# One row-moving copy of P*V's sums goes from ScalarE to VectorE, tile 4's transposition goes behind tile 6's maximum, and V's products are cut in two halves

### What is the reference?

```python
h = _layernorm(x, ln1_g, ln1_b)                    # x: 2 x 1024 x 256
x = _attention(h, h, sa_wq, sa_wk, sa_wv, sa_wo, sa_bo) + x

def _attention(xq, xkv, wq, wk, wv, wo, bo):
    q, k, v = ...                                  # 16 heads of 64 each
    attn = softmax(einsum('bihd,bjhd->bhij', q, k) * 64 ** -0.5)
    out = einsum('bhij,bjhd->bihd', attn, v).reshape(B, S, D_ATTN)
    return out @ wo + bo
```

### What does the change do?

- Of the two copies of P*V's sums that move rows to the other half of OTF, VectorE makes the second one (`bring_up`), behind tile 3's transposition of the next head. ScalarE makes the first one, then waits for VectorE's, and makes the third. The number of ScalarE's copies that the others wait for (`gathered`) goes from three to two per head.
- Tile 4's transposition, which came directly behind tile 3's, comes behind tile 6's maximum, before tile 5's.
- From head 2 on, `project_v` of tile 1 is cut in two: its first 128 rows are made before tile 1's scores, the other 128 after them as before. The wait on `a_op` moves with the first half.

```diff
         def gathered(h):
-            return h + 1 + 2 * summed(h)
+            return h + 1 + summed(h)
...
-            def project_v(u, i, bank):
-                if i == 0:
+            def project_v(u, i, bank, parts=(0, 1)):
+                if i == 0 and 0 in parts:
                     pe.wait_ge(p_wv, u + 1)
-                for j in range(2):
+                for j in parts:
                     for c, (l, r) in enumerate(TERMS):
...
-                last.then_inc(s_v, 1)
+                if 1 in parts:
+                    last.then_inc(s_v, 1)
...
-                        elif t == 1:
-                            pe.wait_ge(a_op, 4 * (h - 2) + 3)
-                        project_v(u, i, W[:, bank, :])
+                        project_v(u, i, W[:, bank, :], (1,) if h > 1 and t == 1 else (0, 1))
                     for g, n, bank in [] if t == 7 and early(h) else PROJ_AT.get((h, t), []):
...
                         project(g, n, W[:, bank, :])
+                    if t == 0 and h > 1 and (h, 1) in V_AT:
+                        u, i, bank = V_AT[h, 1]
+                        pe.wait_ge(a_op, 4 * (h - 2) + 3)
+                        project_v(u, i, W[:, bank, :], (0,))
...
-                    for to, of, col in ((DH, 0, 0), (0, DH, 2 * P)):
-                        nc.scalar.copy(OTF[to:to + DH, BANK:2 * BANK].rearrange("p (a n) -> p a n", a=4),
-                                       W[of:of + DH, :, col:col + P]).then_inc(a_ot, 1)
+                    nc.scalar.copy(OTF[DH:P, BANK:2 * BANK].rearrange("p (a n) -> p a n", a=4), W[0:DH, :, 0:P]).then_inc(a_ot, 1)
+                    act.wait_ge(d_ot, summed(h))
                     nc.scalar.copy(OTF[:, 0:BANK].rearrange("p (t a i) -> p a t i", a=4, i=Q),
                                    W[:, :, P:2 * P].rearrange("p a (t i) -> p a t i", i=Q)).then_inc(a_ot, 1)
...
+            def bring_up(h):
+
+                dve.wait_ge(s_pv, 8 * (h + 1))
+                dve.wait_ge(s_op, 4 * h)
+                V.tensor_copy(OTF[0:DH, BANK:2 * BANK].rearrange("p (a n) -> p a n", a=4), W[DH:P, :, 2 * P:3 * P]).then_inc(d_ot, 1)
...
-                    if t > 0 and not (t == 3 and h > 0 or t == 5 and summing):
+                    if t > 0 and not (t == 3 and h > 0 or t in (5, 6) and summing):
                         turn(*divmod(NT * h + t - 1, NT))
                     if t == LAST_BURST and summing:
-                        turn(h, t)
+                        bring_up(h - 1)
+                    if t == 6 and summing:
+                        turn(h, 4)
+                        turn(h, 5)
...
             for j in range(4):
                 split_m(0, j, SCB[j])
+            bring_up(HS - 1)
             ca_sub(0)
```

More of the change, by code:

```diff
@@ L160, in build_block @@
         s_sc = sem("s_sc"); d_max = sem("d_max"); a_exp = sem("a_exp"); d_tr = sem("d_tr"); d_rd = sem("d_rd")
-        s_pv = sem("s_pv"); a_ot = sem("a_ot"); p_ot = sem("p_ot"); s_op = sem("s_op"); a_op = sem("a_op")
+        s_pv = sem("s_pv"); a_ot = sem("a_ot"); d_ot = sem("d_ot"); p_ot = sem("p_ot"); s_op = sem("s_op"); a_op = sem("a_op")
         s_wt = sem("s_wt"); a_wt = sem("a_wt"); s_m = sem("s_m"); a_m = sem("a_m"); d_m = sem("d_m")
```

### Where does the old version spend its time?

One profiled execution on the slowest core, in us unless ns is written; L12 is line 12 of the kernel. 1 busy time (PEld: TensorE's weight loads), 2 busy tenths in 40 slices (PEclk: granted clock), 3 DMA queues, 4 the chain that ended last, 5 costly groups with the idle time before them and its releaser, 6 DMA issues.

```text
span 1020.2 us, 29707 instructions
## 1 busy us (share of the span) xinstructions
PE 965.8 (95%) x12770; PEld 745.1 (73%) x12770; DVE 801.1 (79%) x915; ACT 641.7 (63%) x1177; POOL 432.3 (42%) x405
## 2 busy tenths in 40 slices
PE   7999999999989999999999999988999999999997
PEld 6666776677766777667776667665688889888887
DVE  4688888889989877889888799998958898554433
ACT  4757766777767666777677777776754554443322
POOL 5114654555553344656545455442442355700000
PEclk9999999999999999999999999999999999999999
DMA  8695456476364644563564653674200001100000
GB/s 183 179 198 132 112 102 129 100 141 130 71 135 76 144 109 101 117 134 95 103 138 100 141 120 70 126 190 92 69 32 12 1 21 43 42 1 21 22 17 26
DMA packets 178115, 96.28 MB, mean 94 GB/s; under 512 B 141120, under 2 KB 158016, under 8 KB 177600
## 3 DMA queue, kind: packets, MB, share of 16 engines
q1 hardware_dynamic: 177984, 94.38, 42.6%
HBM read 56.60 MB, written 12.58 MB: 68 GB/s over the span
## 4 chain that ended last, share of the span: by engine, by line
PE 55%; issue 17%; POOL 11%; ACT 9%; DVE 7%; DMA 0%; SPq 0%; ACTq 0%; DVEq 0%; POOLq 0%
PE W L690 16%; PE SC L770 8%; PE SC L661 8%; PE W L780 4%; PE W L627 4%; PE W L637 3%; ACT f_raw L1064 3%; PE W L949 3%; POOL X L515 3%; POOL QKT L461 3%; PE SC L758 2%; ACT PR L1035 2%; PE W L703 2%; DVE nmax L1271 2%; ACT OTF L1050 1%
## 5 line engine op out<-in xcount | busy, mean ns | idle before, releaser
L1035 ACT ACTIVATE PR<-SC,nmax 128x1024 f32<-128x1024 f32 x256 | 285.9, 1117 | 161.5 <-DVE nmax L1271 158.0
L1271 DVE TENSOR_REDUCE nmax<-SC 128x1 f32<-128x1024 f32 x256 | 305.3, 1207 | 88.2 <-PE SC L661 85.3
L1276 DVE STREAM_TRANSPOSE PR<-PR 128x1024 f32<-128x1024 f32 x256 | 314.4, 1234 | 10.8 <-ACT PR L1035 1.1
L690 PE MATMUL W<-PR,V 32*64 32x256 f32 x8192 | 242.7, 381 | 4.7 <-ACT QKF L1009 2.4
L515 POOL TENSOR_TENSOR X<-f_raw,X 128x512 f32<-128x512 f32 x128 | 161.8, 1289 | 181.6 <-ACT f_raw L1064 181.6
L661 PE MATMUL SC<-QKT 64*128 64x512 f32 x768 | 227.1, 418 | 6.9 <-ACT PR L1035 6.9
L661 PE MATMUL SC<-QKS 64*128 64x512 f32 x768 | 226.9, 417 | 6.0 <-ACT PR L1035 6.0
L690 PEld LDWEIGHTS W<-PR,V 32*64 32x64 f32 x8192 | 188.4, 133 | 53.5 <-issue 28.8
L661 PEld LDWEIGHTS SC<-QKT 64*128 64x128 f32 x768 | 130.2, 185 | 40.5 <-ACT PR L1035 16.6
L661 PEld LDWEIGHTS SC<-QKS 64*128 64x128 f32 x768 | 130.2, 185 | 39.9 <-ACT PR L1035 18.9
L503 POOL TENSOR_TENSOR OTF<-OTF 128x512 f32<-128x512 f32 x25 | 32.3, 1291 | 169.1 <-ACT OTF L1052 169.1
(11 more groups left out here) (138 smaller groups left out, 1647.4 us busy)
## 6 DMA issues: line engine op xcount, KB each, us to landing
V<-scratch_v SPq DMA_DIRECT2D x128, 256.0 KB, 4.9
QKS<-QKT SPq DMA_DIRECT2D x96, 256.0 KB, 3.8
scratch_v<-VST SPq DMA_DIRECT2D x32, 256.0 KB, 4.8
wo<-in_L_xattn_sa_wo_dram SPq DMA_DIRECT2D x64, 64.0 KB, 3.8
f_raw<-in_L_xattn_ff_w_dram SPq DMA_DIRECT2D x12, 256.0 KB, 2.9
X<-in_x_dram SPq DMA_DIRECT2D x4, 512.0 KB, 5.0
w_raw<-in_L_xattn_sa_wk_dram SPq DMA_DIRECT2D x16, 128.0 KB, 4.1
w_raw<-in_L_xattn_sa_wq_dram SPq DMA_DIRECT2D x16, 128.0 KB, 3.8
```

Source lines behind the costliest of these rows:

```text
L690: last = mm(W[cols, a, on:on + 2 * P], V4[s][rows, blk, :], PR[rows, NT * s:NT * s + NT, Q * blk:Q * blk + Q], start=(blk < 2), stop=(blk ...
L1035: nc.scalar.activation(PR[:, NT * s + t, :], SC[t % 2][:, :], ACT.Exp, bias=nmax[:, t % 4:t % 4 + 1], accum_out=den[:, s, t:t + 1]).then_i ...
L1271: V.tensor_reduce(nmax[:, t % 4:t % 4 + 1], SC[t % 2][:, :], AX, ALU.max, negate=True).then_inc(d_max, 1)
L1276: V.transpose(tile, tile).then_inc(d_tr, 1)
```

### What were the times without the change?

| what | before |
|---|---|
| time, median of 3 runs | 1022.4 us (1021.33 to 1022.47) |
| profiled execution: its own time | 1022.12 us |
| profiled execution: span in the trace | 1020.2 us |
| TensorE matmul (PE) busy | 965.8 us, 95% |
| VectorE (DVE) busy | 801.1 us, 79% |
| ScalarE (ACT) busy | 641.7 us, 63% |
| GpSimd (POOL) busy | 432.3 us, 42% |
| mean granted TensorE clock | 0.997 of full speed |

### Faster or slower?

The kernel now needs 1.1% less time.

| what | before | after |
|---|---|---|
| time, median | 1021.87 us (1019.88 to 1022.47, 4 runs) | 1010.18 us (1009.69 to 1012.3, 4 runs) |
| ratio to before, 95% interval | | 0.9893 [0.9873, 0.9913] |
| span of the profiled execution | 1020.2 us | 1008.0 us |
| first copy out of P*V's sums, head 0, to that of head 31 | 67.13 to 751.66 | 67.37 to 739.41 |

The kernel takes 1.1% less. All of it lies in self-attention: from the first copy of head 0 to that of head 31 the time falls from 684.53 to 672.04 us, by 12.5 us, and the span falls by 12.2 us.

The account below looks back on a forecast made before the run. The prediction took the chain from P*V's last product through three copies, addition and projection to scores as the bound; 25 heads times 0.45 us is 11 us, so 1022.4 - 11 = 1011 us, between 1007 and 1016.5.

Parts of the forecast that it names:

- That the chain of copies, addition, projection and scores sets the pace: Self-attention, 25 heads: last P*V product, three copies, GpSimd's addition, output projection and tile 7's scores set the 21.34 us span.
- 0.45 us per head from the shorter chain, with a copy of 0.65 us on VectorE: After P*V: VectorE copies beside ScalarE's first, third copy starts about 514.9 instead of 515.37, tile 7's maximum 0.45 us sooner.
- That VectorE would be just in time for tile 7's maximum: Before tile 7's maximum: VectorE finishes two transpositions at about 519.8, scores allow 519.9; the 1.78 us wait is used up.
- Nothing from V's halves: Around tile 1: halves fill TensorE's waits, but V's eviction on ScalarE and P*V behind it hardly move; nothing put down.
- 25 heads with the same gain: All heads but those in PLAIN: 25 times 0.45 us gives 11 us, 1.1% of the kernel.
- The way to a slower kernel, a copy as long as a maximum, 1.2 us: VectorE's copy takes 1.2 us: tile 5's maximum slips 0.5 us, each head 0.2 us later, 1027 us; slower had chance 0.05.

### Why was the prediction right?

The main cause of the gain is that the row of copies between P*V's sums and GpSimd's addition became 0.50 us shorter in a middle head: from the first copy to the start of the last it took 1.22 us before and 0.72 after. GpSimd's addition, the output projection and tile 7's scores stand behind it in a row, and tile 7's maximum came 0.50 us sooner. It needs both parts of the change on VectorE: the copy made there, and tile 4's transposition out of its way. With the copy on VectorE and V's products cut in halves, but the transposition in its old place, the time stayed at 1022.11 us (ratio to the kernel before 0.9987 [0.9972, 1.0001]); with the late transposition alone it stayed at 1022.37 us (1.0001 [0.9983, 1.0018]); with both parts on VectorE, and V's products left whole, it was 1011.89 us (0.9878 [0.985, 0.9907]). The whole change measured 1010.18 us (0.9893 [0.9873, 0.9913]).

The forecast was 1011 us, between 1007 and 1016.5. Point by point:

- **That the chain of copies, addition, projection and scores sets the pace: right.** In a middle head of the kernels before and after, and of four kernels with only parts of the change, tile 7's maximum came 4.97 or 4.98 us after the start of the last copy, whether that stood 0.72, 1.08 or 1.22 us behind the first. ScalarE's load is not what counts: with one copy less there, but the transposition in its old, earlier place, ScalarE stood still for 0.50 us waiting for VectorE's copy.
- **0.45 us per head from the shorter chain, with a copy of 0.65 us on VectorE: nearly right.** The copy measured 0.69 us and the gain 0.50 us. The third copy stood 0.72 us behind the first, where the forecast had 0.75.
- **That VectorE would be just in time for tile 7's maximum: a little too tight.** It still waited 0.34 us there for TensorE's scores. Where VectorE had other work, the limit was met: in the spans (from ScalarE's first copy of one head to that of the next) that begin in heads 9 and 26, with layer norm's statistics on VectorE, the gain was 0.18 and 0.17 us in place of 0.48 to 0.61.
- **Nothing from V's halves: too low.** With V's products cut in halves and nothing else changed the ratio was 0.9981 [0.9969, 0.9993]. In the trace of the changed kernel the first burst of P*V in a middle head starts 0.09 us sooner, counted from tile 7's maximum of the head before. The argument was that V's eviction on ScalarE has no idle time ahead of it, so that it and the burst hardly move. The eviction did move by only 0.04 us, counted from the same maximum; but by the starts in the trace the burst had not been waiting for it alone (the profile itself names nothing that the burst waited for). It started 0.19 us after the eviction's end, straight behind tile 2's scores on TensorE (0.31 us after the last of them began); with the halves it starts 0.14 us after the eviction's end and 0.48 us after the last of those scores began. So the scores seem to have been the later of the two before, and cutting V's products brought them forward.
- **25 heads with the same gain: too many.** 19 of the 24 spans between heads gained 0.48 to 0.61 us, two gained under 0.2, three went their own ways (below), and head 31 gained nothing: there GpSimd's addition came 0.49 us sooner behind the first copy (1.88 to 1.39 us), but its first output addition at 7.42 us where it was 7.44. Too high a count and too low a gain per head nearly cancelled. Of the 12.5 us that self-attention gained in the two traces, 10.0 stand between the first copy and tile 7's maximum, where the chain is. Another 1.3 stand behind that maximum in 21 spans, where V's halves act, and 1.2 behind it in the three spans below. The forecast had nothing for these two parts. That its sum, 11 us, lies so close to the measured 11.7 is partly luck.
- **The way to a slower kernel, a copy as long as a maximum, 1.2 us:** the copy took 0.69 us, and tile 5's maximum came 0.72 us behind the first copy, where it had been 0.68.

Three spans had parts that the forecast had no term for.

- The span that begins in head 5 became 0.28 us longer: its first burst of P*V, which normally takes 3.71 us, took 4.77 us before and 5.63 after, with a pause that all the kernels have at this place in varying length. The cause of the pause stays open.
- The span that begins in head 11 became 1.55 us shorter. About 0.5 us of it is the chain. The rest is TensorE's clock: the burst took 5.40 us before, at a mean granted clock of 0.55 of full speed, and 3.71 after, at 1.00. With V's halves alone the clock stayed up there too and the span took 23.87 us, where it had been 24.92; with the late transposition alone the clock fell and it took 24.92 again. Each is one trace, so it is not shown whether the change keeps the clock up.
- In the span that begins in head 29 VectorE, which applies layer norm there, works almost without idle time from the copies to tile 7's maximum in both kernels. With a copy more to make, it reached that maximum later, 6.49 us behind ScalarE's first copy where it had been 5.95. The rest of the span took 0.91 us less; why was not tried.

### What carries over to other kernels?

Splitting a row of copies between two engines pays by the time that the last one comes sooner, and only if the second engine is free at that moment: look in its timeline for what it does just then, and move that to where it waits anyway. Here VectorE's wait of 1.78 us ahead of tile 7's maximum took in the moved transposition of 1.2 us and the 0.5 us that the scores came sooner. Count the gain in the heads or tiles that have no other work on the receiving engine, since it is smaller in the others.

### What was not expected of the hardware?

In the changed kernel VectorE's copy of 64 x 512 float32 from PSUM took 0.692 to 0.694 us in all 25 cases, ScalarE's copy of the same shape 0.577 to 0.580 us. The Trainium skill, page "VectorE: DVE Perf Modes", in its section on the TRN2 errata, has 120 cycles plus one per element at 0.96 GHz for PSUM to SBUF, which as an estimate for 512 elements is 0.658 us; the measured copy is longer. The formula for a float32 addition in the same section of the Trainium skill, 151 cycles plus one per element, gives 0.691 us as an estimate, and the measured copy agrees with that, though the formula is stated for another instruction.

The bursts of P*V, 128 matmuls that mostly take 3.71 us, take longer in some heads, for two different reasons. One is TensorE's clock. TensorE's timeline near 299 us of the kernel before, and of the same burst after, each with busy times and clock of that stretch ("PEclk" is the mean granted clock):

```profile
299.49 5.40 PE L690 MATMUL W<-PR,V 32*64 32x256 f32 x128 [1.80 <-ACT QKF L1009]
```

```profile
core 0: us, PE busy (x) PEld busy (x) DVE busy (x) ACT busy (x) POOL busy (x), PEclk, DMA share, GB/s
299.50:303.30 3.80, 3.80 (x80) 3.44 (x88) 3.80 (x6) 1.69 (x3) 3.64 (x5) 0.55 1.37 208
```

```profile
295.37 3.71 PE L691 MATMUL W<-PR,V 32*64 32x256 f32 x128 [1.77 <-ACT QKF L1012]
```

```profile
295.40:299.00 3.60, 3.60 (x128) 3.19 (x128) 3.60 (x6) 1.49 (x3) 3.44 (x5) 1.00 1.28 216
```

A mean of 0.55 says that the clock stood for most of the stretch at 1.2 GHz, the lower of its two levels, and 80 matmuls ran in 3.80 us where 128 ran in 3.60 at 2.4 GHz. In both kernels TensorE had stood still just before, for 1.80 and 1.77 us, so that alone did not decide it; what did was not tried.

The other reason is a pause for which the profile names nothing. In a burst in head 6 it stands behind the 117th matmul, here in the changed kernel, at a granted clock of 1.00:

```profile
166.04 3.67 PE L691 MATMUL W<-PR,V 32*64 32x256 f32 x117
...
170.99 0.68 PE L691 MATMUL W<-PR,V 32*64 32x256 f32 x11 [1.28 <-issue]
```

The pause of 1.28 us was 0.43 us in the kernel before. It stands behind the same matmul in the four kernels with parts of the change too, with 0.16 to 0.46 us. What sets its length was not tried. In a comparison of two kernels by one trace each, such bursts are a spread of a us or two per span that can't be put down to either part of the change.
